# A fused attention and feed-forward kernel: the prologue's order of jobs and the place of the output weights

### What does this kernel compute?

```python
def xattn(q, k, v):                       # q: layernorm(x), k = v: context
    def proj(x, W, bias):                 # (b, s, 512) -> (b, h, s, dk, m)
        return transpose((x @ W.T + bias).reshape(b, s, H, dk, M), (0, 2, 1, 3, 4))
    def interfere(x):
        return x + 0.1 * amp[0] * einsum('bhsdi,hij->bhsdj', x, interference)
    qh, kh, vh = (interfere(proj(...)) for q, k, v)
    scores = einsum('bhqdm,bhkdm->bhqkm', qh, kh) / sqrt(dk)
    out = einsum('bhqkm,bhkdm->bhqdm', softmax(scores, axis=3), vh)
    return out.transpose(...).reshape(b, s, dm) @ Wo.T + bo

x = x + xattn(layernorm(x), ctx, ctx)
h = silu(layernorm(x) @ W_gate.T) * (layernorm(x) @ W_up.T)      # 1376 wide
x = x + h @ W_down.T
```

### What does the change do?

Jobs are placed elsewhere in the list. In the prologue the norm of batch 1 goes behind the first Q stack, and batch 1's K stack and its Q projection (in two halves) go ahead of step 0. The projection of batch 0's V goes from step 2 to steps 0 and 1. The unsplit output weights get a place of their own under `xres` and the tiles that follow it, not under batch 1's stacks; their load is issued at the end of the prologue (`Wo_load`), the split and `bias_dot` go to step 2 and `bias_out` to step 3. Batch 1's stack loads wait for V's weights, not for `bias_dot` and the split, and `xres` waits for those now; the first exponentials wait for `biasT`. Batch 0's projections wait for each quarter of the weights, where they waited for the last. The prologue's PSUM banks go by least recent use, not by a rotating number.

```diff
--- before.py
+++ after.py
@@ -47,7 +47,7 @@
 OPERANDS = dict(norm=-10, xn=-8, xT=-6, xin=-5, half_q=-5, proj_q=-4, stack_q=-3, load_q=-1,
                 split_ctx=-5, cin=-4, half_k=-1, proj_k=0, stack_k=1, load_k=3, half_v=5, proj_v=6)
 
-SECOND = dict(stack_k=0, load_k=2, half_q=0, proj_q=1, stack_q=2, load_q=4, half_v=5, proj_v=6)
+SECOND = dict(stack_q=1, load_k=1, load_q=3, half_v=5, proj_v=6)
 
 THIRD = dict(OPERANDS, norm=-8, xn=-7)
 
@@ -107,13 +107,16 @@
     W = lambda w: [("W", w, k) for k in range(KB)]
     for job in (*W(KW), ("split_ctx", 0), ("norm", 0), ("bias", KW), ("bias", QW), ("xn", 0), ("cin", 0), ("proj", KW, 0),
                 ("xT", 0), ("vpad",), ("xin", 0), *W(QW)[:1], ("stack", KW, 0), ("stack_load", KW, 0), *W(QW)[1:],
-                ("split_ctx", 1), ("norm", 1), ("proj", QW, 0), *W(VW)[:1], ("stack", QW, 0), ("stack_load", QW, 0)):
+                ("split_ctx", 1), ("proj", QW, 0), *W(VW)[:1], ("stack", QW, 0), ("stack_load", QW, 0), ("norm", 1)):
         place(-2, *job)
-    for job in (("xn", 1), *W(VW)[1:2], ("bias", VW), *W(VW)[2:3], ("xT", 1), ("xin", 1), *W(VW)[3:], ("cin", 1),
-                ("biasT",), ("proj", KW, 1), ("Wo",), ("bias_dot",)):
+    for job in (*W(VW)[1:2], ("xn", 1), ("bias", VW), *W(VW)[2:], ("xT", 1), ("xin", 1), ("cin", 1), ("Wo_load",),
+                ("proj", KW, 1), ("half", QW, 1), ("biasT",), ("stack", KW, 1), ("proj", QW, 1)):
         place(-1, *job)
-    place(1, "bias_out")
-    place(2, "proj", VW, 0)
+    place(0, "half", VW, 0)
+    place(1, "proj", VW, 0)
+    place(2, "Wo")
+    place(2, "bias_dot")
+    place(3, "bias_out")
     for b in range(B):
         t = PAIRS * b
         for u in range(GROUPS):
@@ -130,7 +133,8 @@
                     place(t + when["half_" + name], "half", w, b)
                 if "proj_" + name in when:
                     place(t + when["proj_" + name], "proj", w, b)
-                place(t + when["stack_" + name], "stack", w, b)
+                if "stack_" + name in when:
+                    place(t + when["stack_" + name], "stack", w, b)
                 place(t + when["load_" + name], "stack_load", w, b)
             place(t + when["half_v"], "half", VW, b)
             place(t + when["proj_v"], "proj", VW, b)
@@ -165,7 +169,7 @@
 
 def build(nc, x, ctxT, Wq, Wk, Wv, WoT, bq, bk, bv, bo, mix, WgT, WuT, WdT, out):
     steps, at = plan()
-    NO_BANK = ("vpad", "bias_out", "split_ctx", "norm", "xn", "resid", "stats2", "norm2", "Wo", "ffw", "ffw_load", "x2_load", "gate", "up",
+    NO_BANK = ("vpad", "Wo_load", "bias_out", "split_ctx", "norm", "xn", "resid", "stats2", "norm2", "Wo", "ffw", "ffw_load", "x2_load", "gate", "up",
                "half", "half_out", "half_gate", "half_up", "h", "hl", "stack_load", "xin", "cin", "xres", "x1", "x2")
     HALVED = [("proj", *j[1:]) if j[0] == "half" else (j[0][5:], j[1]) for g in steps for j in at.get(g, [])
               if j[0] in ("half", "half_out", "half_gate", "half_up")]
@@ -177,12 +181,11 @@
     banked = [j for g in steps for j in at.get(g, []) if j in JOB or j[0] in ("gate", "up") and j[1] < SHARED]
     BANK, BEFORE, others = {}, {}, 0
     for n, j in enumerate(banked):
-        if n < alone:
-            BANK[j] = n % 8
+        if n < before:
+            free = range(0 if n < alone else 2, 8)
+            BANK[j] = min(free, key=lambda k: max((i for i in range(n) if BANK[banked[i]] == k), default=k - 8))
         elif j[0] == "bias_dot":
             BANK[j] = 3
-        elif n < before:
-            BANK[j] = 2 + n % 6
         elif j[0] in ("proj", "out", "gate", "up"):
             BANK[j] = 5
         else:
@@ -255,7 +258,7 @@
         prep = ExitStack()
         sbp = alloc(prep)
         Wn = [None] * 4
-        for w in (2, 3, 0, 1):
+        for w in (VW, KW, QW):
             Wn[w] = sbp(f"Wn{w}", [P, KB, D])
         BD = sbp("BD", [P, KB, P])
         prep.close()
@@ -275,6 +278,9 @@
         bias = [sb(f"bias{w}", [P, D]) for w in range(2)]
         bob = sb("bob", [P, D])
         Vpad = [sb(f"Vpad{i}", [P, H, M, 32]) for i in range(2)]
+        prep = ExitStack()
+        Wn[3] = alloc(prep)("Wn3", [P, KB, D])
+        prep.close()
         xres = sb("xres", [P, D])
         xn2 = sb("xn2", [P, D])
         x2H = sb("x2H", [P, KB, S], F32R)
@@ -414,8 +420,6 @@
                     sp.dma_start(cin[:, :, :], columns(ctxT[0])).then_inc(c_in, 16)
                     sp.dma_start(xin[:, :], x[0]).then_inc(x_in, 16)
             sp.dma_start(Wn[VW][:, :, :], columns(Wv)).then_inc(w_in[VW], 16)
-            sp.dma_start(Wn[3][:, :, :], columns(WoT)).then_inc(w_in[3], 16)
-            sp.dma_start(bob[:, :], bo).then_inc(bo_in, 16)
 
             def spare_rows(i):
 
@@ -468,6 +472,10 @@
                             if src is kqL:
                                 ended(sp, *j)
                             sp.dma_start(rows[:, part], src[w][:, :, :].bitcast(F32)).then_inc(stack_written[w], 16)
+                    if j[0] == "Wo_load":
+                        sp.dma_start(Wn[3][:, :, :], columns(WoT)).then_inc(w_in[3], 16)
+                        sp.dma_start(bob[:, :], bo).then_inc(bo_in, 16)
+                        spare_rows(1)
                     if j[0] == "stack_load":
                         w = j[1]
                         r = b % RING
@@ -475,17 +483,17 @@
                         sp.wait_ge(stack_written[w], 16 * PARTS * (b + 1))
                         sp.wait_ge(spare_written, 16 * 3 * min(b + 1, 2))
                         if b == 1:
-                            multiplied(sp, "bias_dot")
-                            sp.wait_ge(wo_low, 1)
+                            multiplied(sp, "W", VW, KB - 1)
                         if b >= RING:
                             sp.wait_ge(b_ready, PAIRS * (b - RING + 1))
                         sp.dma_start(st[:, :, :, :].rearrange("p u m t -> p (u m t)").bitcast(F32),
                                      scr[w, b % 2].rearrange("q s u m t -> (q s) (u m t)")
                                      ).then_inc(stack_in[w][r], 16)
-                        if (w, b) == (QW, 0):
-                            spare_rows(1)
                     if j[0] == "xres":
 
+                        if b == 0:
+                            multiplied(sp, "bias_dot")
+                            sp.wait_ge(wo_low, 1)
                         since(sp, x2n_ready, b)
                         since(sp, x1_written, 16 * b)
                         sp.dma_start(xres[:, :], x[b]).then_inc(xres_in, 16)
@@ -609,8 +617,7 @@
                 e = g - LAGP
                 if 0 <= e < B * PAIRS:
                     if e == 0:
-                        ended(act, "bias_out")
-                        act.wait_ge(wo_low, 1)
+                        multiplied(act, "biasT")
                     act.wait_ge(b_ready, e + 1)
                     since(act, v_ready, 2 * (e - PTN + 1))
                     for k in range(2):
@@ -904,10 +911,12 @@
 
         @block.tensor
         def _(pe):
-            def product(out_, lhs, rhs, n, part=None):
+            def product(out_, lhs, rhs, n, part=None, ready=None):
 
 
                 for i in range(n) if part is None else part:
+                    if ready is not None:
+                        ended(pe, *ready, i)
                     for k, (l, r) in enumerate(((0, 0), (0, 1), (1, 0))):
                         last = pe.matmul(out_, lhs(l, i), rhs(r, i), start=(i == k == 0), stop=(i == n - 1 and k == 2))
                 return last
@@ -915,15 +924,14 @@
             def projection(w, b, part):
 
                 ps = PS[:, BANK[("proj", w, b)], :]
-                if b == 0:
-                    ended(pe, "W", w, KB - 1)
                 if w == QW:
                     ended(pe, "xT", b)
                     X = (xTH, xTL)
                 else:
                     pe.wait_ge(low_ctx, b + 1)
                     X = (cH[b % 2], cL[b % 2])
-                return product(ps, lambda p, i: X[p][:, i, :], lambda p, i: (WH, WL)[p][w][:, i, :], KB, part)
+                return product(ps, lambda p, i: X[p][:, i, :], lambda p, i: (WH, WL)[p][w][:, i, :], KB, part,
+                               ("W", w) if b == 0 else None)
 
             def output(b, part):
```

### Where does the old version spend its time?

One profiled execution on the slowest core, in us unless ns is written; L12 is line 12 of the kernel. 1 busy time (PEld: TensorE's weight loads), 2 busy tenths in 40 slices (PEclk: granted clock), 3 DMA queues, 4 the chain that ended last, 5 costly groups with the idle time before them and its releaser, 6 DMA issues. The chain is left out here.

```text
span 422.7 us, 9125 instructions
## 1 busy us (share of the span) xinstructions
PE 406.5 (96%) x3612; PEld 317.4 (75%) x3612; DVE 259.5 (61%) x518; ACT 170.0 (40%) x374; POOL 56.8 (13%) x97
## 2 busy tenths in 40 slices
PE   8899899999999999998998999999999999999996
PEld 8786676777777777776676778688878888888875
DVE  3674778889898898878898557655422125122212
ACT  3541256656546555555755643443311111111110
POOL 2404222113122122212221100000000000000000
PEclk9999999999999999999999999999999999999999
DMA  9977776756766763769251262372110005000002
GB/s 227 370 233 262 220 254 199 247 159 199 246 202 233 217 214 106 228 234 311 96 159 44 79 172 76 111 239 56 62 40 0 2 0 199 2 0 0 2 0 99
DMA packets 61922, 61.25 MB, mean 145 GB/s; under 512 B 6600, under 2 KB 49608, under 8 KB 59816
## 3 DMA queue, kind: packets, MB, share of 16 engines
q1 hardware_dynamic: 58872, 60.11, 44.8%
q0 software_dynamic: 2048, 0.54, 0.6%
q10 hardware_dynamic: 960, 0.02, 0.1%
HBM read 41.11 MB, written 19.92 MB: 144 GB/s over the span
## 5 line engine op out<-in xcount | busy, mean ns | idle before, releaser
L617 ACT ACTIVATE PT<-PS 128x512 f32<-128x512 f32 x128 | 69.5, 595 | 72.0 <-PE PS L989 70.1
L784 DVE TENSOR_REDUCE mx<-PS 128x4 f32<-128x512 f32 x128 | 82.2, 684 | 14.8 <-PE PS L980 13.7
L574 POOL DMA_DIRECT2D Qst<-nmT x64 | 36.8, 579 | 150.8 <-ACT nmT L583 150.5
L980 PEld LDWEIGHTS PS<-Kst,Qst 24*128 24x128 f32 x512 | 33.3, 185 | 25.6 <-issue 19.3
L761 DVE SCALAR_TENSOR_TENSOR cin<-xin,PS 128x512 f32<-128x512 f32 (+1 forms) x22 | 15.1, 687 | 59.3 <-ACT xin L603 59.1
L980 PE MATMUL PS<-Kst,Qst 24*128 24x128 f32 x512 | 42.3, 283 | 2.4 <-DVE mx L784 1.1
L989 PE MATMUL PS<-Qst,Kst 26*128 26x128 f32 x512 | 42.3, 283 | 0.0
L603 ACT ACTIVATE xin<-PS 128x512 f32<-128x512 f32 (+1 forms) x22 | 13.1, 598 | 66.2 <-PE PS L912 64.2
L1012 PE MATMUL PS<-PT,Vpad 128*32 128x128 f32 x1024 | 37.9, 277 | 0.4 <-ACT reg L624 0.4
L912 PE MATMUL PS<-x2H,gH 128*128 128x512 f32 (+1 forms) x88 | 35.1, 399 | 1.4 <-DVE kq L769 1.1
L912 PE MATMUL PS<-x2H,uH 128*128 128x512 f32 (+1 forms) x88 | 34.9, 396 | 0.0
(11 more groups left out here) (125 smaller groups left out, 781.1 us busy)
## 6 DMA issues: line engine op xcount, KB each, us to landing
stack_scratch<-kqH SPq DMA_DIRECT2D x32, 256.0 KB, 2.9
Kst<-stack_scratch SPq DMA_DIRECT2D x8, 1024.0 KB, 5.3
Qst<-stack_scratch SPq DMA_DIRECT2D x8, 1024.0 KB, 4.8
stack_scratch<-kqL SPq DMA_DIRECT2D x16, 256.0 KB, 3.1
fin<-in_WgT_dram SPq DMA_DIRECT2D x10, 256.0 KB, 3.2
fin<-in_WuT_dram SPq DMA_DIRECT2D x10, 256.0 KB, 3.6
fin<-in_WdT_dram SPq DMA_DIRECT2D x10, 256.0 KB, 3.8
cin<-in_ctxT_dram SPq DMA_DIRECT2D x8, 256.0 KB, 5.1
```

The costliest lines, as they stand in the source:

```text
L574: pool.dma_start(Qst[slot(j[1])][RROWS + p:P:SLOT, u, :, :].bitcast(F32), nmT[q % 2][4 * M * p:4 * M * (p + 1), :].bitcast(F32)).then_inc( ...
L617: act.activation(PT[e % PTN][:, k, :, :], PS[:, 2 + k, :].rearrange("p (c t) -> p c t", c=4), ACT.Exp, scale=DK ** -0.5).then_inc(exp_read ...
L784: dve.tensor_reduce(mx[:, 2 * i + k, :], PS[:, k, :].rearrange("p (m t) -> p m t", m=M), AX.X, ALU.max, negate=True).then_inc(max_ready, 1)
L980: last = pe.matmul(PS[:, h, m * S:m * S + S], Q[SLOT * q:SLOT * q + RROWS, u, m, :], K[SLOT * q:SLOT * q + RROWS, u, m, :], start=True, st ...
```

### How fast was the old version?

| | before |
|---|---|
| time, median of 3 runs | 426.7 us (424.38 to 427.95) |
| the profiled execution: time, span | 424.46 us, 422.7 us |
| TensorE busy (PE) | 406.5 us, 96% |
| TensorE weight loads (PEld) | 317.4 us, 75% |
| VectorE busy (DVE) | 259.5 us, 61% |
| ScalarE busy (ACT) | 170.0 us, 40% |
| GpSimd busy (POOL) | 56.8 us, 13% |
| granted TensorE clock (PEclk), all slices | 9 tenths or more |

### Did it help?

Change in run time: +0.87%.

The changed kernel takes 430.71 us, the median of 15 executions (427.46 to 434.78), against 426.7 us for the kernel before: ratio 1.0087, 95% interval 1.0054 to 1.0120. It is slower by 0.9%. The profiled execution took 433.02 us, 2.3 us more than the median, and the profiled one of before 424.46 us, 2.2 us less than its median: the two traces differ by twice what the medians do.

The account below looks back on a forecast made before the run. The prediction took TensorE to bound the kernel, with idle time to win only in the prologue: 1.3 + 0.6 = 1.9 us off 426.7, little lost later, gives 424.8 us, 421.3 to 428.0 in 8 of 10 cases.

Parts of the forecast that it names:

- TensorE bounds the kernel; the change adds no work: Whole kernel: TensorE is busy 42.45 of 43 us in an ordinary batch; only its idle time in the prologue can be won.
- 1.3 us off the wait of the first Q projection and 0.6 us off the one before the second quarter of V's weights: Prologue: most of TensorE's waits of 1.46 us for Q weights and 0.80 us for a bank goes, 1.9 us together.
- The product of the output weights with V's bias moves to step 2, even on TensorE: Ahead of the first scores: 3.5 us leave, batch 1's Q projection and K transposes replace them; the 3.5 return in step 2.
- GpSimd's subtraction has room until step 7: Steps 2 to 5: the 4.51 us subtraction lies among the shifts and has room until step 7; no cost counted.
- the forecast gain: Prologue: 1.9 us of TensorE's idle time removed, with little of it lost later, off 426.7 us.
- Earlier stacks of batch 1 win nothing, as the old ones were in time: Batch 1's stacks: having them earlier gains nothing, since the old ones came in time; no cost counted.
- Little of it lost later, since the steps behind are TensorE's: Steps after the prologue: TensorE is the limit there, so little of the 1.9 us is lost.
- The way to end slower that was named: Step 2: ScalarE and TensorE stand for late output weights, shifts queue behind GpSimd's 4.51 us; 4 to 5 us exposed, 429.5 us.

Follow-up runs that it names:

- changed, both put back: The changed kernel with batch 1's Q stack reloaded at step 4 and the output weights loaded at the head of the DMA queue again; 431.68 us, ratio 1.0117.

### Why was the prediction wrong?

The prediction was 424.8 us, 421.3 to 428.0, with 7% on slower by over 1%; measured were 430.71 us, 0.9% slower than before and above the range.

**The main cause of the slowdown.** The Q stack of batch 1 is reloaded at step 3 instead of step 4, and in the in-order DMA queue that puts it in front of the rows of x for batch 3. The reload waits for scratch writes that are late themselves, since the output weights' 1 MB and bo's 0.25 MB now stand in front of the K stack's writes. So the rows of x went out at 53.69 us instead of 46.27, VectorE stood 4.19 us for them, TensorE 3.70 us behind VectorE, and its clock fell to half meanwhile and stayed there until past 68 us, which cost another 2.4 us: 6 us in the profiled execution. With the reload alone put back to step 4, both are gone, and the kernel takes 427.66 us, 0.9994 of the time before (0.9957 to 1.0031), where the change takes 430.71 us and 1.0087 (1.0054 to 1.0120). Both halves are needed. The kernel before with only the new order takes 1.0020 (0.9998 to 1.0041), and the changed kernel with its new order but the 1.25 MB behind the writes has the rows in time and no wait at that place (it takes 431.64 us all the same, as it stands 3.24 us for the output weights).

**The steps of the prediction, one by one.**

- "TensorE bounds the kernel; the change adds no work": right. 3612 matmuls before and after, and from step 15 to step 52 the distance between the two traces does not move from 5.3 us by more than 0.1.
- "1.3 us off the wait of the first Q projection and 0.6 us off the one before the second quarter of V's weights": right in the sum, with a step missing. Both waits went whole, 1.46 and 0.80 us, but TensorE then stood 0.67 us for the reload of batch 0's Q stack, which the prediction did not have. The first scores started at 35.00 instead of 36.86 us, 1.9 us earlier.
- "The product of the output weights with V's bias moves to step 2, even on TensorE": right; it started at 41.37 us without a wait, but only just, as the weights issued at 31.33 us took 9.9 us to land. At step 6 the kernel was still ahead, by 0.7 us.
- "GpSimd's subtraction has room until step 7": wrong. I had asked only whether the shifts, GpSimd's small DMAs of the maxima into the Q stack, would be held up. While it ran, VectorE's copy of 16 columns took 1.47 us instead of 0.17 and ended with it; TensorE stood 1.02 and 0.65 us behind VectorE, and of a lead of 2.1 us at step 3 0.4 were left at step 4. That is most of the forecast gain; 1.3 us of it are the copy's, about 0.4 the addition of the bias product (0.68 us on VectorE), which the change put into the same step. With the subtraction in quarters the copy took 0.90 us, but the next instruction 1.19 us.
- "Earlier stacks of batch 1 win nothing, as the old ones were in time": this is the step that failed. It looked at who waits for the moved load and not at what stands behind it in the queue. The moved load wins nothing, and holds back the one that matters: a cost put at nothing that measured 6 us in the profiled execution and, with the reload put back, 3 us between the medians (430.71 and 427.66 us).
- "Little of it lost later, since the steps behind are TensorE's": failed with it. TensorE is the limit only as long as VectorE, with 37.8 of 43 us busy in an ordinary batch, gets its operands.
- The way to end slower that was named (ScalarE and TensorE standing in step 2 for output weights that come late) did not occur in the changed kernel. It did occur when the weights were loaded only behind the K stack's writes: TensorE stood 3.24 us, and the kernel took 431.64 us.

**The clock's share.** A mean granted clock c over a span costs at most (1 - c) times the span, and just that if TensorE has work throughout; c is known to three digits for every execution. Means over all executions:

| kernel | executions | time, us | (1 - c) x span, us | the rest, us |
|---|---|---|---|---|
| before (with the experiments) | 32 | 426.8 | 2.5 | 424.3 |
| changed | 15 | 430.8 | 5.8 | 425.0 |
| changed, Q reload at step 4 | 10 | 427.4 | 3.7 | 423.7 |
| before, Q reload at step 3 | 10 | 427.2 | 2.2 | 425.1 |
| changed, weights loaded at the head | 4 | 432.3 | 7.9 | 424.5 |
| changed, weights loaded behind the K stack | 4 | 431.3 | 6.5 | 424.9 |
| changed, both put back | 4 | 431.8 | 6.9 | 424.9 |
| changed, Q reload at step 4, subtraction in quarters | 10 | 427.7 | 4.0 | 423.7 |

The change costs 4.0 us on average, and up to 3.3 of them are the clock's. It is an upper bound: in the profiled execution 7.3 us are counted so, but in part of the half-clock time TensorE stood or had finished its work. The rest is not good to a microsecond: the kernel before with only the new order shows 0.8 us more of it than the kernel before, though in its trace the same steps run no later until step 52. So the table does not show that anything of the prologue's 1.9 us reaches the end once the reload is put back; in that trace the lead is gone at step 15.

The clock's fall is not in every execution either. Five of the 15 executions of the changed kernel had a mean clock of 0.994 to 0.996 and took 427.46 to 429.24 us. A stretch at half clock as long as the one behind the 3.70 us wait, 6.8 us, would alone bring the mean down to 0.992. These five are still not below the median of before.

TensorE: Matmul & The Clock Gate, of the Trainium skill, describes this in "HAM oscillation — how this bites in real kernels": waits for data let the throttle come back, so that what follows starts at the low clock. The trace agrees, with 3.70 us of wait and then a granted clock of 0.50. SBUF — State Buffer, of the Trainium skill, says in "Who interferes with whom" that VectorE and GpSimd share a pair of ports which, where a VectorE instruction uses it (a cast can, a reduce never does on this chip), whoever issues first holds for its whole instruction. The trace agrees: the copy that started at 46.99 us ended at 48.46 us, the subtraction at 48.43, while VectorE's two maxima at 45.67 us, beside the same subtraction, took 1.29 us as they do elsewhere.

**What stays open.** The profiled execution of the changed kernel loses another 3.3 us at step 54, where TensorE waits 1.82 us for a shift's DMA and the clock falls for some 7 us; the one with the reload put back loses 2.4 us there, after a wait of 2.2 us. The profiled one of before waits 1.05 us there at full clock, but the kernel before with only the new order waits 0.98 us there, has the clock at half for about 3.4 us, and loses 1.4 us. The changed kernel:

```profile
200.00:209.00 9.00, 7.18 (x77) 5.10 (x75) 5.79 (x13) 3.40 (x8) 1.69 (x3) 0.62 0.68 232
```

That stretch is the same code in all, and the kernel before too has a mean clock of 0.994 over its executions, so most of them have a dip somewhere; where, only the profiled ones show. How much of the clock's share comes from steps 6 to 9 and how much from step 54 is therefore not settled, nor how often the fall at steps 6 to 9 occurs. It was not tried to put VectorE's copy and GpSimd's subtraction apart in time, which would show whether the rest of the forecast gain can be had.

### What carries over to other kernels?

Before a load is moved one step earlier, read the in-order queue that issues it: list what stands behind it in that step, when the thing it waits for is really there, and when the followers are wanted. A load that gains nothing by going first should go last. Price a wait of some 3 us of the bounding TensorE at about double or more: here 3.70 us cost 2.4 us more at half clock, 3.24 us another 3.0, and 3.27 us some 5 (12 us at 0.57); a prologue that is tightened until its transfers are only just in time can lose more in such waits than it has gained.

### What did the runs show of the hardware?

- Waits of TensorE of 2.5 to 3.7 us were followed each time by a granted clock of 0.5 for several microseconds: after 3.70 us at 58.9 us (0.50 until shortly after 68 us), after 3.27 and 2.47 us at the first scores (0.57 and 0.50 between 38 and 50 us), after 3.24 us for the weights (0.51 between 46 and 50 us, eight matmuls in 6.69 us instead of 3.67).
- Shorter waits went either way, so the length of a wait alone does not tell. At step 4, 1.02 us in the changed kernel and 1.25 us with the Q reload put back were followed by no fall, 1.46 us with the subtraction in quarters by one until past 56 us. Near 200 us, 1.05 us in the kernel before was followed by none, 0.98 us in the kernel before with the new order by one of about 3.4 us.
- VectorE's 16-column copy beside GpSimd's 128x2048 subtraction took 1.47 and 1.71 us instead of 0.17, and beside its quarters 0.90 us with 1.19 us for the instruction behind it; each ended within 0.04 us of the GpSimd instruction beside it.
- The 1 MB of output weights took 9.0 us to land when issued at 8.8 us and 9.9 us when issued at 31.3 us, and what is queued behind it pays: the 0.25 MB writes of the scratch took up to 9.1 us to land in the changed kernel between 30 and 60 us, where the median of such writes is 2.9 to 3.1 us.
